# Both cross-attention layers of a two-layer latent model: last sums, output projection, and the second layer's query projection rearranged

## The diff under test

- First layer, last chunk: GpSimd adds only head 0 into `sum0`; VectorE adds heads 1, 2 and 3.
- Both layers, end: the bias row is the first product of an output tile. Output tile 0 gets bias and its first two parts, then the denominators are computed, then the rest of tile 0, tile 1, the first two parts of tiles 2 and 3 (in PSUM banks of their own), and then the last two parts as they come. The denominators are inverted by VectorE straight from PSUM, in two halves; ScalarE's copy is gone.
- Second layer, opening: the query projection is split into four blocks (batch x half of the heads). Block 0 runs ahead of the keys of chunk 0, blocks 1 to 3 in steps 1 to 3; the output weights are turned in steps 4 and 5 and copied by ScalarE. The padding of the output weights moves to GpSimd in the stage before, the low parts of the weights are computed while the layer norm waits for its square root, and ScalarE calls Sqrt once at the stage's start.

The diff, without the changed semaphore totals:

```diff
@@ -203,6 +203,14 @@
...
+        def output_bank(n):
+            return bank[2 + n][:, 0:D] if n < 2 else score[0][:, 512 * (n - 2):512 * (n - 2) + D]
+        def query_bank1(j):
+            return score[0][:, 0:S] if j == 0 else mix[:, 0:S]
@@ -595,7 +603,7 @@
...
                         pool.wait_ge(a["d"], a.n("d", u))
-                    for h in range(3):
+                    for h in range(3 if g + 1 < CHUNKS else 1):
                         count = 2 * (3 * g + h)
@@ -611,6 +619,12 @@
...
                 pool.engine_nop().then_inc(set1["pad"], 1)
+                link(pool.memset(wo_pad[:], 0.0))
+                pool.wait_ge(set1["w"], 64)
+                for o in range(2):
+                    last = pool.tensor_copy(wo_pad[:, o, :].rearrange("p (h d) -> p h d", d=32)[:, :, 0:16],
+                                            wo_nat[:, o, :].rearrange("p (h d) -> p h d", d=16))
+                last.then_inc(set1["pad"], 1)
@@ -826,9 +840,9 @@
...
                         queries(t // NCH + 1, t % NCH - 2)
-                sums(UNITS - 1)
             def weights1():
+                act.activation(shift[0:1, 0:1], ones[0:1, 0:1], ACT.Sqrt)
                 for n in range(3):
@@ -890,6 +904,9 @@
...
                             values(u, i, 1)
+                        if t in (4, 5):
+                            act.wait_ge(set1["wop"], t - 3)
+                            act.activation(wout1[:, 2 * (t - 4):2 * (t - 4) + 2, :], mix[:].rearrange("p (k n) -> p k n", k=2), ACT.Copy).then_inc(set1["wTc"], 1)
                         if t == NCH:
@@ -1140,8 +1156,9 @@
...
                 def sums(u):
-                    pe.wait_ge(a["acc"], a.n("acc", 6 * NCH * (u + 1)))
-                    pe.wait_ge(a["accd"], a.n("accd", 2 * NCH * (u + 1)))
+                    last_four = 4 if u == UNITS - 1 else 0
+                    pe.wait_ge(a["acc"], a.n("acc", 6 * NCH * (u + 1) - last_four))
+                    pe.wait_ge(a["accd"], a.n("accd", 2 * NCH * (u + 1) + last_four))
                     dst = place_free(a, NCH * (u + 1) + LAG, "d")
@@ -1205,17 +1222,34 @@
...
-                for n in range(TT):
-                    if n == 0:
-                        pe.wait_ge(a["o"], a.n("o", 2))
-                    if n == 2:
-                        sums(UNITS - 1)
-                        pe.wait_ge(a["o"], a.n("o", 4))
-                    if n >= 2:
-                        pe.wait_ge(setup["res"], n - 1)
-                    for k in range(4):
-                        mm(bank[2 + n % 2][:, 0:D], oT[:, k, 128 * n:128 * n + 128], wout[:, k, :], start=(k == 0), stop=False)
-                    mm(bank[2 + n % 2][:, 0:D], ones[0:1, :], row[0:1, 0:D], start=False, stop=True).then_inc(setup["op"], 1)
+                def bias_row(n):
+                    mm(output_bank(n), ones[0:1, :], row[0:1, 0:D], start=True, stop=False)
+                def heads(n, k):
+                    return mm(output_bank(n), oT[:, k, 128 * n:128 * n + 128], wout[:, k, :], start=False, stop=(k == 3))
+                pe.wait_ge(a["o"], a.n("o", 3))
+                bias_row(0)
+                for k in range(2):
+                    heads(0, k)
+                sums(UNITS - 1)
+                for k in range(2, 4):
+                    last = heads(0, k)
+                last.then_inc(setup["op"], 1)
+                bias_row(1)
+                for k in range(4):
+                    last = heads(1, k)
+                last.then_inc(setup["op"], 1)
+                for n in range(2, 4):
+                    bias_row(n)
+                    for k in range(2):
+                        heads(n, k)
+                for k in range(2, 4):
+                    pe.wait_ge(a["o"], a.n("o", 2 + k))
+                    for n in range(2, 4):
+                        last = heads(n, k)
+                        if k == 3:
+                            last.then_inc(setup["op"], 1)
@@ -1230,18 +1264,24 @@
...
-                def queries():
-                    pe.wait_ge(set1["wTc"], 1)
-                    for n in range(2):
-                        for f in range(2):
-                            last = mm(score[0][:, 512 * n:512 * n + 512], wqT1[:, f, 128 * n:128 * n + 128], xnT[:, f, :], start=(f == 0), stop=(f == 1))
-                        last.then_inc(set1["qp"], 1)
-                def output_weights():
-                    pe.wait_ge(set1["pad"], 2)
-                    for k in range(4):
+                def queries(j):
+                    b, n = divmod(j, 2)
+                    if j >= 2:
+                        pe.wait_ge(set1["q"], j)
+                    for f in range(2):
+                        last = mm(query_bank1(j), wqT1[:, f, 128 * n:128 * n + 128], xnT[:, f, S * b:S * b + S], start=(f == 0), stop=(f == 1))
+                    last.then_inc(set1["qp"], 1)
+                def output_weights(j):
+                    if j == 0:
+                        pe.wait_ge(set1["pad"], 2)
+                        pe.wait_ge(set1["q"], 4)
+                    else:
+                        pe.wait_ge(set1["wTc"], 2)
+                    for k in (2 * j, 2 * j + 1):
                         for o in range(2):
-                            last = nc.tensor.transpose(score[1][:, 256 * k + 128 * o:256 * k + 128 * o + 128],
+                            last = nc.tensor.transpose(mix[:, 256 * (k % 2) + 128 * o:256 * (k % 2) + 128 * o + 128],
                                                        wo_pad[:, o, 128 * k:128 * k + 128], ident[:])
@@ -1282,6 +1322,8 @@
...
                             if i == 0:
+                                if u == 0:
+                                    pe.wait_ge(set1["wTc"], 3)
                                 clear_mix(a, u)
@@ -1331,16 +1373,19 @@
...
                     if t == 0:
+                        pe.wait_ge(set1["wTc"], 1)
+                        queries(0)
                         pe.wait_ge(set1["whl"], 2)
                     if t == 1:
-                        queries()
-                        output_weights()
-                        pe.wait_ge(set1["q"], 2)
-                        pe.wait_ge(set1["wop"], 2)
+                        pe.wait_ge(set1["q"], 1)
                     if g < 0:
...
                                 maxima(t - 1, h)
+                            if h == 6 and 1 <= t <= 3:
+                                queries(t)
+                            if h == 6 and t in (4, 5):
+                                output_weights(t - 4)
                             if h == 1:
@@ -1681,6 +1726,8 @@
...
                 v.tensor_scalar(mv[:, :, 1], mv[:, :, 1], EPS, None, ALU.add).then_inc(ln["var"], 1)
+                if n == 3:
+                    weights1()
                 dve.wait_ge(ln["std"], ln.n("std", 1))
@@ -1721,6 +1768,16 @@
...
+            def divide_last(a, n, oT, den, sums):
+                b, half = unit_of(UNITS - 1)
+                out = oT[:, 2 * half + n, S * b:S * b + S]
+                dve.wait_ge(a["d"], a.n("d", UNITS))
+                dve.wait_ge(a["ob"], a.n("ob", UNITS))
+                v.reciprocal(den[:, n, :], sums[:, S * n:S * n + S]).then_inc(a["rd"], 1)
+                dve.wait_ge(a["rd"], a.n("rd", UNITS + n))
+                return v.tensor_tensor(out, out, den[:, n, :], ALU.mult)
@@ -1753,6 +1810,15 @@
...
+                def last_sums(h):
+                    dve.wait_ge(a["p"], a.n("p", 4 * CHUNKS - 3 + h))
+                    dve.wait_ge(a["acc"], a.n("acc", 6 * (CHUNKS - 1)))
+                    for half in range(2):
+                        if half or h > 1:
+                            dve.wait_ge(a["accd"], a.n("accd", 2 * (CHUNKS - 1) + 2 * (h - 1) + half))
+                        v.tensor_tensor(sum0[:, h, :], sum0[:, h, :], P[:, h, 512 * half:512 * half + 512], ALU.add).then_inc(a["accd"], 1)
@@ -1792,34 +1858,42 @@
...
                         divide(a, g // NCH - 1, oT0, den0[:]).then_inc(a["o"], 1)
-                    if g >= 0:
+                    if g == CHUNKS - 1:
+                        for h in (1, 2, 3):
+                            last_sums(h)
+                    elif g >= 0:
                         sums(g)
...
                         low_queries(t // NCH, t % NCH - 1)
-                divide(a, UNITS - 1, oT0, den0[:]).then_inc(a["o"], 1)
+                dve.wait_ge(a["o"], a.n("o", 3))
+                for n in range(2):
+                    divide_last(a, n, oT0, den0[:], bank[0]).then_inc(a["o"], 1)
                 residual(set0)
...
                     dve.wait_ge(setup["op"], n + 1)
-                    v.tensor_tensor(x[:, n, :], bank[2 + n % 2][:, 0:D], x[:, n, :], ALU.add).then_inc(setup["res"], 1)
+                    v.tensor_tensor(x[:, n, :], output_bank(n), x[:, n, :], ALU.add).then_inc(setup["res"], 1)
+            def weights1():
+                for n, (lo, hi) in enumerate(((wk_lo, wk_hi), (wv_lo, wv_hi))):
```

(37 more changed lines are left out.)

## The computation

```python
# x: (2, 256, 256), ctx: (2, 4096, 256), all float32
def _L0_xattn_ref(x, context, Wq, Wk, Wv, Wo, bo):      # 8 heads of 64
    q, k, v = heads(x @ Wq), heads(context @ Wk), heads(context @ Wv)
    attn = softmax(einsum('bhnd,bhmd->bhnm', q, k) * 64 ** -0.5)
    out = einsum('bhnm,bhmd->bhnd', attn, v)
    return merge(out) @ Wo + bo                          # (.., 512) @ (512, 256)

def _L1_xattn_ref(query, key, value, wq, bq, wk, bk, wv, bv, wo, bo):   # 16 heads of 16
    Q, K, V = (heads(y @ w.T + b) for y, w, b in ((query, wq, bq), (key, wk, bk), (value, wv, bv)))
    attn = softmax(einsum('bhqd,bhkd->bhqk', Q, K) / sqrt(16))
    return merge(einsum('bhqk,bhkd->bhqd', attn, V)) @ wo.T + bo

x = x + _L0_xattn_ref(_layernorm(x), ctx, ...)
x = x + local_and_latent_attention(_layernorm(x), ...)
x = x + dense_expert_mixture(_layernorm(x), ...)
x = x + _L1_xattn_ref(_layernorm(x), ctx, ctx, ...)
x = x + rwkv(_layernorm(x), ...)
x = x + chunked_expert_mixture(_layernorm(x), ...)
```

## Where the time went without the edit

| | |
|---|---|
| time, median of 3 | 1801.49 us |
| the profiled execution: time, span | 1800.53 us, 1798.8 us |
| busy: TensorE, VectorE, ScalarE, GpSimd | 87%, 60%, 41%, 28% of the span |
| mean granted TensorE clock over the span | 0.918 of full |
| end of the first layer: last product with the values ends; last residual ends | 577.2; 599.1 us |
| end of the second layer: the same | 1599.8; 1619.0 us |
| opening of the second layer: normalised x turned (L1028) starts; keys of chunk 0 (L1304) start | 1004.1; 1009.8 us |
| last addition of GpSimd into `sum0` (L608) in the first layer ends | 581.6 us |
| keys and values of chunk 0 on TensorE (L1304, L1051): start, end | 1009.8, 1016.3 us |
| the query projection after them (L1237), eight records of 512 columns | 3.60 us |
| denominators of the second layer's last unit on TensorE (L1327) | 1.13 us |
| VectorE between turning and keys: L1813 memset, L1816 two copies, L1713 two subtractions | 0.91, 0.49, 1.28 us |
| 577.0 to 599.1 us: TensorE busy; granted clock | 16.40 us; 0.77 |

### One profiled run, no edit

The page is one execution under the profiler, slowest core; times in us unless marked ns, Lnnn a source line. Parts: engine busy times, 40 slices in busy tenths (PEclk is TensorE's granted clock), DMA queues, the critical chain, the costliest instruction groups (busy, mean ns, idle before and its releaser), DMA issues. The chain is left out here.

```text
span 1798.8 us, 26051 instructions
## 1 busy us (share of the span) xinstructions
PE 1561.7 (87%) x9943; PEld 1153.8 (64%) x9943; DVE 1071.2 (60%) x1684; ACT 744.7 (41%) x996; POOL 503.4 (28%) x630
## 2 busy tenths in 40 slices
PE   7989999999999668859999687999999899984298
PEld 6767777777877457738888554555565455442288
DVE  6856666666552564345665598777776776016641
ACT  4535555544544132223443111555455455852120
POOL 1005534434569000000000300544444444730000
PEclk9989999999999776759999898999999999996599
DMA  4333333322321100022222122111111110000253
GB/s 164 146 95 100 118 132 104 129 88 90 106 65 42 36 1 1 0 72 94 93 71 92 47 94 94 71 71 48 48 71 71 48 71 1 2 1 24 94 189 103
DMA packets 68527, 134.24 MB, mean 75 GB/s; under 512 B 8722, under 2 KB 38980, under 8 KB 68420
## 3 DMA queue, kind: packets, MB, share of 16 engines
q1 hardware_dynamic: 68228, 132.74, 22.5%
q10 hardware_dynamic: 192, 0.05, 0.0%
HBM read 98.64 MB, written 17.30 MB: 64 GB/s over the span
## 5 line engine op out<-in xcount | busy, mean ns | idle before, releaser
L850 ACT ACTIVATE P<-score 128x1024 f32<-128x1024 f32 x256 | 255.3, 1023 | 169.8 <-PE score L1262 169.8
L641 POOL CAST st<-ef 32x512 fp32r<-32x512 f32 x384 | 235.7, 614 | 313.0 <-PE score L1262 268.7
L1843 DVE TENSOR_REDUCE mx<-bank 128x1 f32<-128x512 f32 x384 | 247.3, 686 | 103.4 <-PE bank L1277 101.9
L1051 PE MATMUL bank<-c_hi,w_split 128*128 128x512 f32 x512 | 178.1, 411 | 19.4 <-ACT arena L947 5.9
L1262 PE MATMUL score<-qs,st 97*128 97x512 f32 x512 | 173.9, 429 | 5.0 <-DMA qs<-shift 3.8
L606 POOL TENSOR_TENSOR sum<-sum,P 128x512 f32<-128x512 f32 x84 | 111.6, 1329 | 192.5 <-ACT P L764 192.5
L764 ACT ACTIVATE P<-score 128x1024 f32<-128x1024 f32 x128 | 129.4, 1025 | 74.1 <-PE score L1087 71.7
L1277 PE MATMUL bank<-ef,qm 128*128 128x512 f32 x384 | 142.3, 431 | 18.5 <-DVE mx L1843 13.7
L1733 DVE TENSOR_REDUCE mx<-bank 128x1 f32<-128x512 f32 x192 | 123.5, 686 | 52.2 <-PE bank L1101 43.9
L1051 PE MATMUL bank<-w_split,c_hi 128*128 128x256 f32 x768 | 147.3, 291 | 0.6 <-ACT v L860 0.6
L1051 PEld LDWEIGHTS bank<-c_hi,w_split 128*128 128x128 f32 x512 | 99.0, 193 | 58.4 <-issue 13.3
(11 more groups left out here) (329 smaller groups left out, 2683.9 us busy)
## 6 DMA issues: line engine op xcount, KB each, us to landing
c_hi<-split_ctx SPq DMA_DIRECT2D x48, 512.0 KB, 3.3
c_lo<-split_ctx SPq DMA_DIRECT2D x48, 512.0 KB, 4.3
w<-k SPq DMA_DIRECT2D x128, 128.0 KB, 3.5
arena<-in_L_ffn_w SPq DMA_DIRECT2D x16, 1024.0 KB, 5.2
arena<-in_L_ffn_W SPq DMA_DIRECT2D x16, 1024.0 KB, 5.4
c_in<-in_ctx SPq DMA_DIRECT2D x16, 512.0 KB, 3.9
split_ctx<-c_hi SPq DMA_DIRECT2D x16, 512.0 KB, 3.6
split_ctx<-c_lo SPq DMA_DIRECT2D x16, 512.0 KB, 4.5
```

The lines of the kernel that those rows point to most:

```text
L641: pool.tensor_copy(st1[32 * block:32 * block + 32, k, :], ef1[rows, g % ERING, part, :].bitcast(F32)).then_inc(a[f"st{k}"], 16)
L850: act.activation(P1[:, index % PRING, :], score[n % 2][:], ACT.Exp).then_inc(a["p"], 1)
L1051: last = mm(dst, l, r, start=(n == 0), stop=(n == len(pairs) - 1))
L1843: v.tensor_reduce(mx1[:, u % 2, i, n:n + 1], bank_of(a, g + 1, f"m{n}")[:], AX.X, ALU.max).then_inc(a["red"], 1)
```

## Forecast, written ahead of the run

Three stretches of waiting were taken to set the gain: 9.3 + 7.4 + 8.3 = 25.0 us off the 1801.49 us known then, giving 1776.5 us, range 1769 to 1785; VectorE paces the second layer after its first maxima.

## On the chip

Change in run time: -1.6%.

The changed kernel takes 1771.05 us (median, 1770.04 to 1773.03), the kernel before 1800.78 (1799.85 to 1802.83): ratio 0.9835, 95% interval 0.9818 to 0.9852, or 29.7 us less. Forecast were 25.0 less, counted from the 1801.49 us known then.

The account below looks back on a forecast made before the run.

Parts of the forecast that it names:

- End of the first layer: First output tile to last residual: TensorE never stops, 10.2 + 2.0 + 0.5 us, end near 589.8; saved 9.3 us.
- when the last sums are whole: End of the first layer: sums whole by about 579 us, the first output tile starting at 577.1.
- End of the second layer: First output tile to last residual: TensorE's chain 10.2 + 1.1 + 0.5, near 11.8 us instead of 19.2; saved 7.4.
- Opening of the second layer: Only query block 0 ahead of keys and values; maxima start near 1016 instead of 1025.5: 9.5 us, net 8.3.
- The charge for later query scalings: After the second layer's first maxima VectorE sets the pace, so its three later query scalings (0.4 us each) cost 1.2.
- What was forecast at nothing: Outside the three stretches: nothing in front of them moves, and the stages behind only start earlier.
- The clock's fall across the second layer: Denser work lowers the granted clock from 0.97 by 5 to 6 per cent: 31 us lost, end 1807; slower 0.02.

## Looking back

### Why the prediction held, point by point

The kernel went from 1800.8 to 1771.1 us because three stretches in which TensorE stood still or ran at half its clock were filled: the opening of the second cross-attention gave 12.1 us, the end of the first 8.2, the end of the second 7.6. Forecast were 1776.5 us and a range of 1769 to 1785; the sign, the three places and the time within the range were right. Too large by 1.1 us was the first layer's end; too small by 3.8 us was the opening net of its later charge. They offset each other in part, so the sum of the three, 25.0 against 27.9, is closer than its terms.

**End of the first layer, forecast 9.3 us, measured 8.2.** The forecast had TensorE working without a stop for 12.7 us: four tiles, the denominators, and the last residual behind them. It took 13.8. The mis-sized term is when the last sums are whole: 1.9 us after the first output tile was forecast, 2.6 measured, and TensorE waited 0.93 us for them. VectorE's additions could start only once GpSimd had finished the chunk before (575.1 us), and the first two took 1.68 and 1.65 us beside GpSimd's own, against a median of 0.69 for its six. The Trainium skill, "SBUF — State Buffer", section "SBUF: two separate sides", says that of all engines only VectorE and GpSimd share a port pair to it, and that an addition of two SBUF inputs and a GpSimd operation that reads SBUF hold the pair one at a time, so one of them waits; the trace agrees, with 0.69 us alone and 1.68 beside.

**What the reordering gives, and what the clock gives.** When the kernel before got nothing new but eleven idle products on TensorE (nobody reads them), in the waits of 5.2 and 5.9 us ahead of output tile 2 while VectorE inverts the sums, its first layer's end went from 22.0 to 17.9 us and its second from 19.2 to 17.7, since tiles 2 and 3 then took 5.1 us instead of 9.2 and 6.6. So in these traces 4.1 of the 8.2 us and 1.5 of the 7.6 are the clock, the rest is work moved beside the reciprocal. The Trainium skill, "TensorE: Matmul & The Clock Gate", Part 1, lists two states of the clock by activity, 1.2 and 2.4 GHz, the slower after inactivity; the trace agrees, with a granted clock of 0.50 in the opening before (1009.8 to 1014.2 us, after a wait of 3.75 us) and 1.00 in both ends of the changed kernel.

**The additions on VectorE.** They look like a side issue, but with GpSimd doing them again in the otherwise changed kernel the end took 17.3 us instead of 13.8: the sums came 1.9 us later, and the wait of 2.80 us on TensorE brought its clock down for the next products, another 1.6.

**End of the second layer, forecast 7.4 us, measured 7.6.** Here the sums wait for nothing on GpSimd, and the chain of four tiles, the denominators and the last residual (10.2 + 1.1 + 0.5 us) was right: 11.6 measured, at a mean clock of 1.00. That the saving agrees within 0.2 us is partly luck, for the old end's length is not fixed: the same instructions took 19.2 us in this trace of the kernel before and 21.6 with only the opening's preparations moved.

**Opening of the second layer, forecast 8.3 us net, measured 12.1.** The mechanism held, the size did not. From the stage's start to the first maxima 17.4 us were forecast and 14.9 measured. Two terms account for it. Keys and values were kept at 6.5 us and took 5.6, as the query block ahead of them took the first 1.5 us of the slow clock. And the query block started 7.8 us after the stage's start. The forecast gives no term for this, but first maxima at 1016 less 6.5 and 1.5 put it at 1008.0, 9.4 us after the stage's start at 998.6. Of the 1.6 us between, 1.2 had no source in the trace of the kernel before, where VectorE's copy of the turned x ended at 1006.8, 8.2 us after the start:

```profile
1006.12 0.69 DVE L1692 COPY P<-bank 128x512 f32<-128x512 f32 x1 [2.06 <-PE bank L1028]
```

The other 0.4 is about what the square root gave: after the variance its answer was there in 0.24 us instead of 0.73, since ScalarE had loaded its table at 979.5 us, in the stage before, and not at 1000.9, during the layer norm. The Trainium skill, "ScalarE: Activation LUTs", section "What ACT_TABLE_LOAD costs", gives 1283 ns for the load itself; the trace agrees, each of its rows has 1.28 us.

**The charge for later query scalings, forecast 1.2 us, did not show.** VectorE does run the three, 1.4 us together, and it is busy 86.9 of the 94.8 us from the first maxima to the first scores. But that stretch is 94.8 us against 95.8 before, for VectorE waited 1.0 us less for TensorE's maxima and 1.3 less for ScalarE's keys, and TensorE's mean clock in it was 0.99 instead of 0.93:

```profile
1025.50:1121.30 95.80, 74.66 (x345) 53.13 (x346) 85.65 (x89) 15.44 (x24) 8.59 (x15) 0.93 0.24 88
```

```profile
1006.40:1101.20 94.80, 74.23 (x368) 53.62 (x366) 86.85 (x92) 17.22 (x27) 9.10 (x15) 0.99 0.27 100
```

The first is of the kernel before, the second of the changed one. In the other traces the stretch took 95.5 to 95.9 us with the old opening and 94.7 to 95.5 with the new, so part of the 1.0 is spread. That the clock, and not something else, paid for the scalings was not tested.

**Blocks or preparations.** With the padding, the low weights and the early square root alone, the opening took 23.3 us; with the query projection in blocks and the output weights in later steps as well, 14.9. These two are thus worth 8.5 us together. In the kernel before, TensorE's projection (3.6 us), the second half's scaling (0.75), the masking (3.7) and the copy of the output weights (1.2) stood in a row behind the values and in front of the first maxima:

```profile
1016.15 3.60 PE L1237 MATMUL score<-P,wqT 128*128 128x512 f32 x8
...
1019.79 0.75 DVE L1874 TENSOR_SCALAR qT<-score,bias 128x512 f32<-128x512 f32 x1 [0.97 <-PE score L1237]
1020.58 3.73 DVE L1827 TENSOR_SCALAR qm<-qT,mask_16th 128x256 fp32r<-128x256 f32 x8
...
1024.22 1.21 DVE L1878 COPY wout<-score 128x1024 f32<-128x1024 f32 x1
```

Now a quarter of the projection stands ahead of the keys, the masking runs beside keys and values, and the copy comes later.

**What was forecast at nothing.** The stretch between the ends of the first layer and the second's start became 1.0 us shorter, the rest of the program 0.6. Where TensorE ended the first layer at full clock without a wait (the changed kernel, the ends alone, both runs with idle products) that stretch took 397.5 to 398.5 us, elsewhere 399.4 to 399.5; with the additions back on GpSimd it took 399.4 although tiles 2 and 3 ran at the full clock, so the clock at that end does not explain it by itself. What differs is the clock in the second sub-layer, on the same instructions. Up to 31 us behind the first layer's end the changed kernel was 0.7 us slower there; over the next 14 us it was 1.1 us faster, where 48 records of TensorE took 7.1 us at a mean clock of 0.76 and in the kernel before 8.1 at 0.73 (with the additions back on GpSimd 8.2, also at 0.73); what follows gave the rest. Why the clock differed there stays open. The two windows, before and after:

```profile
629.29:644.16 14.87, 8.14 (x48) 8.03 (x48) 8.96 (x21) 2.42 (x9) 0.00 (x0) 0.73 0.00 0
```

```profile
623.88:637.68 13.80, 7.07 (x48) 6.96 (x48) 8.96 (x21) 2.42 (x9) 0.00 (x0) 0.76 0.00 0
```

The 2.0 us more ahead of the first output tile come and go among executions of the same instructions: with the opening alone changed 579.5 us, with only its preparations 577.3. The clock's fall across the second layer, the way to a slower kernel, did not come: from the first maxima to the first output tile the mean was 0.97 before and 0.98 after, over the whole span 0.918 and 0.929.

### What to carry to other kernels

At the end of a stage, sort the output work by what it needs: start the chain of the late operand first (here the denominators), and do what is ready while that chain runs, not ahead of it; a wait on TensorE costs its own length and can cost the slow clock of what follows, here 4.1 us behind a wait of 5.2 and nothing behind one of 0.93. In an opening, ask of each operation in front of the first work of the engine that sets the pace how much of it that work needs; here it was a quarter of the query projection. A split operation can be nearly free where the engine that takes it waits anyway, but measure the sum at the stretch and not by the ratio of whole runs, if 2 to 4 us are to be told apart.

### What the runs showed of the hardware

How long the slow clock lasts was not the same for the same instructions. The end of the second layer, the same instructions after the same wait of 5.9 us, took 19.2 us in the kernel before, 19.5 with only the opening changed and 21.6 with only the preparations moved; in the last, tiles 2 and 3 ran 9.1 us at a mean clock of 0.57, in the kernel before 6.6 at 0.78:

```profile
1610.50:1620.00 9.50, 9.07 (x20) 5.81 (x20) 1.00 (x3) 0.00 (x0) 0.00 (x0) 0.57 0.00 0
```

```profile
1611.90:1619.05 7.15, 6.65 (x20) 4.55 (x20) 1.07 (x3) 0.00 (x0) 0.00 (x0) 0.78 0.00 0
```

So a gain taken from such a stretch has a spread of at least 2.4 us of its own. With the new ends, where TensorE stays busy, no such spread showed in the few traces there are: 13.82 and 13.83 us for the first end in two, 11.59 to 11.60 for the second in three. A wait of 0.93 us in the changed kernel left the clock at 1.00; one of 2.80 us, with the additions on GpSimd, was followed by a mean of 0.67 over the next 5.2 us.
